# Cross attention's prologue for one batch, the other queries stacked inside the loop, and empty expert tiles moved to the front

### What does this kernel compute?

```python
x = x + cross(layernorm(x), ctx)      # 16 heads of 16; scores = Q K^T / 4
        # softmax over axis=1 of [b, i, j, h]: over the queries i, for each context row j
x = x + self_attention(layernorm(x))  # 16 heads of 64, cosine scores
x = x + experts(layernorm(x))         # argmax over 8 router logits; out = relu(h W1)^2 W2 of that expert
```

### What was edited?

Only batch 0's two token tiles pass through the whole prologue ahead of the loop. The other three batches are normalised, turned and projected there too (partly on GpSimd and ScalarE), but split on GpSimd in the loop's first iteration and stacked by DMAs in iterations 1 to 3. ScalarE takes over key copies and issues some loads and six of the twelve query sends. `wqkv` is loaded behind SyncE's loop, beside `wout`; the prologue's scratch moves to where they will lie. In the expert stage the three last tile numbers are processed first (`order`), `turn_rows` gets a branch on the tile's expert, and the fourth gather is issued ahead of the others.

```diff
 # SyncE
-            for m in range(MT):
-                send(m, m, 0)
-                sp.wait_ge(q_split, m + 1)
-                for r, (_, part) in enumerate(PAIRS):
-                    sp.dma_start(sb["q"][DK * r:DK * (r + 1), HM * m:HM * (m + 1), :], qp[:, m, part, :])\
-                        .then_inc(q_sent[m], 16)
-            sp.dma_start(sb["wqkv"][:, :, :], dram["wqkv"]).then_inc(sb["attn_in"], 16)
+            sp.sem_inc(k_sent[0], SENT // 2)
+            send(0, 0, 0, k_first)
+            for step, rows in ((1, (0, 3, 5)), (3, (1, 4)), (4, (2,))):
+                sp.wait_ge(qa_step, step)
+                for r in rows:
+                    stack_queries(sp, 1, r, 0, T, qa_sent[1])
+            send(1, 1, 0)
+            def stack_later(n, half):
+                for k in range(1, 4):
+                    with sp.If(n < k + 1):
+                        with sp.If(n > k - 1):
+                            sp.wait_ge(qb_step, QB_STEPS)
+                            for m in range(MT):
+                                stack_queries(sp, m, 2 * (k - 1) + half, T, B * T, qb_sent)
...
+                stack_later(n, 0)
...
+                stack_later(n, 1)
+            sp.wait_ge(x_biased, 1)
+            sp.dma_start(sb["wqkv"][:, :, :], dram["wqkv"]).then_inc(sb["attn_in"], 16)
             sp.dma_start(sb["wout"][:, :, :], dram["wout"]).then_inc(sb["attn_in"], 16)
 # GpSimd, in the loop
+                    with pool.If(n < 1):
+                        later_queries(slot)
+                        if slot == 2 * JC - 1:
+                            pool.wait_ge(bo_in, 16)
+                            nc.gpsimd.tensor_tensor(sb["x"][:, :, :], sb["x"][:, :, :],
+                                                    bo.unsqueeze(1).to_broadcast([P, TT, D]), ALU.add)\
+                                .then_inc(x_biased, 1)
 # ScalarE
+            act.wait_ge(qa_step, 1)
+            for r in (0, 3, 5):
+                stack_queries(act, 0, r, 0, T, qa_sent[0])
...
+            act.wait_ge(qa_step, 3)
+            for r in (1, 4):
+                stack_queries(act, 0, r, 0, T, qa_sent[0])
+            act.wait_ge(qa_step, 4)
+            stack_queries(act, 0, 2, 0, T, qa_sent[0])
 # TensorE
+            pe.wait_ge(qa_copied, MT)
+            for i in range(3):
+                pe.wait_ge(turned_out, 2 + i)
+                queries(i + 1, later_bank(i), qb_ready)
             pe.wait_ge(zeroed, 2)
+            pe.wait_ge(k_first, SENT // 2)
+            pe.wait_ge(qa_sent[0], 16 * len(PAIRS))
+            for u in range(2 * AHEAD):
+                if u == SRING - 1:
+                    pe.wait_ge(qb_copied, 1)
+                scores(u, u, 0, 0)
             pe.wait_ge(k_sent[0], SENT)
...
+                    with pe.If(n > NB - 2):
+                        pe.wait_ge(qb_sent, 16 * MT * len(PAIRS))
 # VectorE: batch 0 split in four operations over both halves
-            for m in range(MT):
-                split_queries(m)
-                copy_values(0, m, 0)
+            dve.wait_ge(qa_copied, MT)
+            f, r, p = qf[:, :, 0:T], qr[:, :, 0:T], qp[:, :, :, 0:T]
+            nc.vector.tensor_copy(p[:, :, 0, :], f).then_inc(qa_step, 1)
...
+            nc.vector.tensor_tensor(p[:, :, 2, :], r, p[:, :, 1, :], ALU.subtract).then_inc(qa_step, 1)
 # experts
-            for i in range(XS_RING):
-                gather(i)
+            gather(FRONT)
+            for i in range(XS_RING):
+                if i != FRONT:
+                    gather(i)
...
+            def turn_rows(i, e):
+                with pe.If(e < E):
+                    pe.wait_ge(xs_in[i % XS_RING], 16 * (i // XS_RING + 1))
...
+                    mm.then_inc(xt_ready, 1)
+                with pe.If(e > E - 1):
+                    pass_by().then_inc(xt_ready, 1)
...
                 if i < LAST:
-                    turn_rows(i + 1)
+                    turn_rows(i + 1, expert_of(i + 1))
...
-    order = np.arange(SLOT_TILES, dtype=np.float32)
+    order = np.array(list(range(SLOT_TILES - 1, SLOT_TILES - 1 - FRONT, -1)) + list(range(SLOT_TILES - FRONT)),
+                     np.float32)
```

More of the change, by code:

```diff
@@ L62 @@
 NOWHERE = 4096.0
+FRONT = 3
 CONST = {}
@@ L68, with layer_norm_vector @@
     CONST[_name] = (_at, _at + _size)
-def layer_norm_vector(dve, nc, x, out, stat, t0, t1, step, root, part=0):
+def layer_norm_vector(dve, nc, x, out, stat, t0, t1, step, root, part=0, upto=TT, stages=(1, 2)):
     var, std, inv, corr = (stat[:, t0:t1, i] for i in range(7, 11))
@@ L83, in link @@
         dve.wait_ge(step, base + k[0])
[L85 to L91, removed]
+    if 1 in stages:
+        for t in range(t0, t1):
+            last = nc.vector.bn_stats(stat[:, t, 0:6], x[:, t, :])
+        link(last)
+        for t in range(t0, t1):
+            last = nc.vector.bn_aggr(stat[:, t, 6:8], stat[:, t, 0:6])
+        link(last)
+        nc.vector.tensor_scalar(var, var, EPS, None, ALU.add).then_inc(step, 1)
+    if 2 not in stages:
+        return
     dve.wait_ge(root, part + 1)
-    k[0] += 1
-    assert k[0] == LN_VAR
+    k[0] = LN_VAR
     link(nc.vector.reciprocal(inv, std))
@@ L101, in layer_norm_vector @@
     assert k[0] == LN_INV
-    for t in range(t0, t1):
+    for t in range(t0, min(t1, upto)):
         nc.vector.tensor_scalar(out[:, t, :], x[:, t, :], stat[:, t, 6:7], stat[:, t, 9:10],
@@ L116, in layer_norm_root, with normalised @@
     nc.scalar.activation(stat[:, t0:t1, 8], stat[:, t0:t1, 7], ACT.Sqrt).then_inc(root, 1)
+def normalised(engine, x, out, stat, t):
+    return engine.tensor_scalar(out[:, t, :], x[:, t, :], stat[:, t, 6:7], stat[:, t, 9:10], ALU.subtract, ALU.mult)
 def turn_half(pe, nc, xn, banks, ident, half, turned):
@@ L162, in cross_attention @@
         inv = buf("inv", [P, 2, H])
-        early = sb["pj"][:, 3:7, :, :].rearrange("p e a d -> p (e a d)")
-        pr = early.rearrange("p (a h t) -> p a h t", a=2, t=T)
+        pr = sb["pj"][:, 3:7, :, :].rearrange("p e a d -> p (e a d)").rearrange("p (a h t) -> p a h t", a=2, t=T)
         oT = buf("oT", [P, NG, T])
[L167 to L171, removed]
+        late = sb["pj"][:, 0:3, :, :].rearrange("p e a d -> p (e a d)")
+        xnT = late[:, 0:TT * D].rearrange("p (k t) -> p k t", k=KT)
+        qf = late[:, TT * D:2 * TT * D].rearrange("p (m t) -> p m t", m=MT)
+        qr = late[:, 2 * TT * D:3 * TT * D].rearrange("p (m t) -> p m t", m=MT)
+        wq = sb["wout"][:, 0:KT, :]
+        bo = sb["wout"][:, KT, :]
         qp = buf("qp", [P, MT, PARTS, B * T], BF16)
         stat = buf("qstat", [P, TT, 11])
-        bq = buf("bq", [P, MT])
+        bq = buf("bq", [P, 2, MT])
         xn = sb["xn"]
@@ L178, in cross_attention @@
         pp = ctx.enter_context(nc.psum_tensor("pp", [P, BANKS, 2, D], F32))
-        x_in, wq_in, bo_in = sem("x_in"), sem("wq_in"), sem("bo_in")
+        x_in = [sem("x_in0"), sem("x_in1")]
+        wq_in, bo_in = sem("wq_in"), sem("bo_in")
         wk_in, wv_in, wo_in = sem("wk_in"), sem("wv_in"), sem("wo_in")
         ident_ready = sem("ident_ready")
-        ln_step, ln_root = sem("ln_step"), sem("ln_root")
+        lna_step, lna_root = sem("lna_step"), sem("lna_root")
+        lnb_step, lnb_root, lnb_high = sem("lnb_step"), sem("lnb_root"), sem("lnb_high")
+        bq_scaled = sem("bq_scaled")
         turned, turned_out = sem("turned"), sem("turned_out")
-        q_ready = sem("q_ready")
-        q_step, q_split = sem("q_step"), sem("q_split")
-        q_sent = [sem(f"q_sent{m}") for m in range(MT)]
+        qa_ready, qa_copied, qa_step = sem("qa_ready"), sem("qa_copied"), sem("qa_step")
+        qb_ready, qb_copied, qb_step = sem("qb_ready"), sem("qb_copied"), sem("qb_step")
+        qa_sent, qb_sent = [sem("qa_sent0"), sem("qa_sent1")], sem("qb_sent")
         x_biased = sem("x_biased")
@@ L198, in cross_attention @@
         k_sent = [sem("k_sent0"), sem("k_sent1")]
+        k_first = sem("k_first")
         s_ready = sem("s_ready")
@@ L208, in cross_attention, with later_bank, stack_queries @@
         SENT = 16 * MT * len(PAIRS)
+        QB_STEPS = 4 * MT
         block = ctx.enter_context(nc.Block())
+        def later_bank(i):
+            return (ps[:, SRING - 1, :, :], po[:, 0:2, :], po[:, 2:4, :])[i]
+        def stack_queries(eng, m, r, q0, q1, sent):
+            _, part = PAIRS[r]
+            eng.dma_start(sb["q"][DK * r:DK * (r + 1), HM * m:HM * (m + 1), q0:q1], qp[:, m, part, q0:q1])\
+                .then_inc(sent, 16)
         @block.sync
@@ L215, in load, with send @@
                 sp.dma_start(cT[:, parity, :, :], dram["ctxT"][bass.ds(c, 1), :, :, :]).then_inc(ctx_in[parity], 16)
-            def send(m, tile, parity):
+            def send(m, tile, parity, first=None):
                 for r, (part, _) in enumerate(PAIRS):
@@ L221, in send @@
                     sp.dma_start(ks[DK * r:DK * (r + 1), parity, HM * m:HM * (m + 1), :], kp[:, m, part, :])\
-                        .then_inc(k_sent[parity], 16)
```

(208 more changed lines are left out.)

### What did one profiled run look like?

How to read it: one execution, slowest core, us unless ns; L and a number is a source line. 1 busy time by engine, 2 the same in 40 slices (tenths; PEclk the granted TensorE clock), 3 DMA queues, 4 the chain that set the end, 5 groups by cost and what they waited for, 6 DMA issues and landing times. The chain is left out here.

```text
span 1423.8 us, 33368 instructions
## 1 busy us (share of the span) xinstructions
PE 1259.8 (88%) x9015; PEld 610.0 (43%) x9015; DVE 1051.7 (74%) x1944; ACT 1128.5 (79%) x4586; POOL 335.5 (24%) x365
## 2 busy tenths in 40 slices
PE   5299999989999999999998999998689898985995
PEld 3133333334333334433333433333346555563764
DVE  6188888888888887888888888888654747474223
ACT  1299999999999999999999999999565756461222
POOL 3022222222122221222222222222004224052221
PEclk9599999999999999999999999999999999997998
DMA  6945543545444553435544345434140000143110
GB/s 145 183 79 78 80 74 59 77 65 78 63 73 70 78 74 60 74 59 81 80 63 72 59 73 79 71 59 74 57 190 1 7 7 29 49 165 96 40 35 10
DMA packets 71211, 102.06 MB, mean 72 GB/s; under 512 B 8604, under 2 KB 61473, under 8 KB 68832
## 3 DMA queue, kind: packets, MB, share of 16 engines
q1 hardware_dynamic: 69216, 96.33, 37.2%
q0 software_dynamic: 1920, 4.99, 1.2%
HBM read 44.66 MB, written 4.06 MB: 34 GB/s over the span
## 5 line engine op out<-in xcount | busy, mean ns | idle before, releaser
L320 ACT ACTIVATE pj<-ps,nmax 128x256 f32<-128x256 f32 x2048 | 933.0, 1045 | 54.4 <-DVE nmax L511 54.3
L320 ACT ACTIVATION_READ_ACCUMULATOR pj<-ps,nmax 128x1 f32 x2048 | 870.2, 779 | 0.0
L511 DVE TENSOR_REDUCE nmax<-ps 128x2 f32<-128x512 f32 x1024 | 687.7, 688 | 145.9 <-PE ps L354 138.1
L354 PE MATMUL ps<-q_stacked,ks 96*128 (+1 forms) x2048 | 405.5, 281 | 93.3 <-ACT pj L320 30.1
L354 PEld LDWEIGHTS ps<-q_stacked,ks 96*128 96x128 bf16 x2048 | 134.3, 98 | 483.8 <-ACT pj L320 349.2
L364 PE MATMUL po<-pj,vs 128*32 128x256 f32 x4096 | 324.3, 392 | 4.7 <-POOL vs L280 4.7
L280 POOL TENSOR_TENSOR vs<-pj,inv 128x256 f32<-128x256 f32 x128 | 79.4, 620 | 630.5 <-DVE inv L517 609.0
L338 PE MATMUL pp<-cT,wk 128*128 128x256 f32 x512 | 161.1, 400 | 10.1 <-DMA bv<-bv_dram 9.6
L343 PE MATMUL pp<-wv,cT 128*128 128x256 f32 x512 | 154.8, 385 | 0.0
L364 PEld LDWEIGHTS po<-pj,vs 128*32 128x32 f32 x4096 | 82.5, 108 | 110.7 <-issue 97.9
L728 POOL TENSOR_TENSOR spr<-spr,sinv 128x512 f32<-128x512 f32 x64 | 66.5, 1039 | 188.1 <-DVE sinv L986 188.1
(11 more groups left out here) (154 smaller groups left out, 990.6 us busy)
## 6 DMA issues: line engine op xcount, KB each, us to landing
ks<-kp SPq DMA_DIRECT2D x384, 128.0 KB, 4.4
cT<-ctxT_dram SPq DMA_DIRECT2D x32, 512.0 KB, 3.3
fc<-fc_dram SPq DMA_DIRECT2D x8, 1024.0 KB, 12.5
pj<-pj_dram SPq DMA_DIRECT2D x2, 2048.0 KB, 7.8
q_stacked<-qp SPq DMA_DIRECT2D x12, 256.0 KB, 14.2
pj<-wqkv_dram SPq DMA_DIRECT2D x1, 3072.0 KB, 31.8
pj<-pj_dram SPq DMA_DIRECT2D x1, 3072.0 KB, 9.9
x<-x_dram SPq DMA_DIRECT2D x1, 1024.0 KB, 5.6
```

The source lines that it names most:

```text
L320: last = nc.scalar.activation(pr[:, par, h, :], ps[:, (2 * g + half) % SRING, i, :], ACT.Exp, bias=nmax[:, par, h:h + 1], accum_out=total[ ...
L354: mm = nc.tensor.matmul(ps[:, local % SRING, i, :], ks[:, parity, h, P * (jt % JC):P * (jt % JC + 1)], sb["q"][:, h, bass.ds(q0, T)], star ...
L511: nc.vector.tensor_reduce(nmax[:, jt % 2, 2 * hp:2 * hp + 2], ps[:, local % SRING, :, :], AX.X, ALU.max, negate=True).then_inc(max_ready, 1)
```

### How fast was the old version?

| what | value |
|---|---|
| median of three runs | 1424.86 us (1423.38 to 1425.76) |
| the profiled execution: its own time, its span | 1425.58 us, 1423.8 us |
| PE, ScalarE, VectorE, GpSimd busy | 1259.8, 1128.5, 1051.7, 335.5 us |
| `ks` sends: 384 of 128 KB | median 4.4 us from issue to landing |
| `q_stacked` sends: 12 of 256 KB | 14.2 us |
| `wqkv` load: one of 3072 KB | 31.8 us |
| real expert tiles (96 matmuls at L1252, 8 each) | 12 of 15 |

### Did it help?

Change in run time: -0.63%.

The changed kernel takes 1415.16 us (median of four runs, 1414.08 to 1417.85) against 1424.47 us before (four runs too): a ratio of 0.9937 with a 95% interval of 0.992 to 0.9954, 9.3 us less. The profiled execution has a span of 1413.6 us.

A forecast was written before the change was run, and what follows sets the result against it. ScalarE's exponentials were taken to set the main loop's pace. From 1424.9 us, 29 saved at the loop's start, 2 given back in the loop and 7 lost in the expert stage made about 1405 us, range 1395 to 1414.

The forecast's parts named there:

- the expert stage: Whole expert stage, tail, front and real tiles together: forecast to end about 7 us later (0 to 12).
- The loop's earlier start: Start of the main loop: in effect at 34.5 us instead of 63.4, about 29 us saved (24 to 33).
- 2 us given back in the loop: Main loop: tests and waits added to 16 iterations, and later queries' work on GpSimd, cost 2 us.
- The tail: End of the expert stage: about 10.5 us of empty tiles leave it.
- the front: Experts' numbers to first real hidden matmul: about 15 empty steps of some 1.1 us delay it, 11 us lost.
- 0.6 us in each real tile for the added load, 7 us: Expert stage's later tiles: one more load each, between short transposes, costs 0.6 us in each of 11 tiles, 7 us.

### Why was the prediction wrong?

The change removed 9.3 us where 20 had been forecast, because the expert stage gave back 12.9 us (forecast 7) and batch 1 waited some 5 us for its queries: with the old expert stage and the new prologue the kernel took 1402.25 us, against 1415.16 with both and some 1424.5 with neither. Nearly all of the 12.9 us is one thing, the register load and the two branches added to `turn_rows`, the step that transposes a tile's rows on TensorE: with them taken out again, and all else as changed, the kernel took 1404.24 us, 10.9 us less. The two terms that were put too small, 12.7 us against 7 in the real tiles and 7.2 against 2 in the loop, are 10.9 us together; what was missing of the forecast is 10.2 (1415.16 against 1405).

- **The loop's earlier start, forecast at 29 us: right.** Counted without the stop after the first eight exponentials, its start moved from 63.4 to 34.15 us, 29.3 us. One batch's queries are sent from 17.27 us on and the first scores start at 33.01; before, four batches' queries went out from 29.64 us on, beside keys and the 3 MB load, and the scores went on at 65.83, when the last of them had landed. What the fewer bytes and the moved load are each worth no run separates.
- **2 us given back in the loop: wrong, 7.** The prediction spread small costs over 16 iterations, and on balance those are nil: batches 1 to 3 take 714.8 us, 714.9 before. It passed over the deadline that the change creates: the other batches' queries are stacked piece by piece through iteration 3, and batch 1's first scores stand at that iteration's end. The last piece is issued at 262.4 us, behind the keys, TensorE stands still for 5.2 us and then runs for 7 us at a granted clock of 0.69 on average. With that piece sent half an iteration earlier the wait goes, the clock stays at 1.00, the first batch ends 7.1 us earlier in the trace, and the kernel takes 1410.57 us.
- **The tail: right; the front: nearly.** The three empty tiles take 10.6 us less at the end (forecast 10.5), and at the front, between the experts' numbers and the first real hidden matmul, 12.5 us more (forecast 11). With the empty tiles put last again, and the new branch kept, the kernel took 1415.99 us: the new order gains nothing that shows against 1415.16.
- **0.6 us in each real tile for the added load, 7 us: the step that failed most.** The mechanism held, but the cost was nearly twice as large: ten of the twelve real tiles have a hole of about 1 us, 10.6 us in all, and from the first real hidden matmul to the end of the last real output the stage takes 12.7 us more (115.5 against 102.8). Without load and branches that stretch is back at 102.6 us.

The size could have been estimated from the trace of before, where the loads of the other steps show the same median of 302 ns. A step's bill stands in the rows of TensorE's sequencer (PEldq), here of the changed kernel: L1418 loads an expert's number into a register, L1365 and L1373 are the two tests of `turn_rows` (counts, durations in ns as least/median/most, first and last start):

```profile
L1418 PEldq TENSOR_LOAD <-expert_int x75: 296/302/539, 1275.3 to 1402.9; - x75
L1418 PEldq FUSED_REGOPS  x75: 146/151/169, 1275.8 to 1403.2; - x75
...
L1365 PEldq COMPARE_BRANCH  x15: 68/68/233, 1276.1 to 1387.6; - x15
...
L1373 PEldq COMPARE_BRANCH  x15: 73/213/228, 1276.4 to 1387.8; - x15
```

The load's 0.30 us, its register operations' 0.15 and the two branches' 0.07 and 0.21 are 0.73 us, and an empty step took 1.05 us or a little more from one matmul to the next. The prediction counted 0.6 us of such a step, which takes the other 0.5 as hidden by queued work. But `turn_rows` gives TensorE 0.22 us of work and `turn_hidden` (the transposes of the hidden values) before it 0.88, and the second half of `hidden` behind them already had such a step of its own. An estimate from these numbers: two steps of 1.05 us against 1.10 us of work leave 1.0 us uncovered, which is the hole; one step against the same work leaves none, and before, `hidden` followed `turn_rows` with hardly a gap. With the load alone put back, TensorE's waits of this kind came to 6.8 us, against 11.9 with load and branches and 1.5 without either, so by that trace the load is a little over half of the cost and the branches the rest; the time of that kernel, 1417.74 us, does not bear this out.

The Trainium skill (DMA: Bandwidth & Descriptors, Latency and other measured facts) gives about 600 ns as the floor of a `tensor_load`; the loads here, of one number from a tile in SBUF, took 302 ns, half of that, and the measured figure is the one used above. The Trainium skill (Advanced Engine Details and Errata, Control Flow Timing) has a compare-and-branch at about 108 ns; these rows show 68 ns for the one that falls through in a real tile and 213 for the one that jumps, one below and one above it.

Still open: what fills the end of the 5.2 us at batch 1's start, as the DMA engines have nothing left to move from 268.6 us on and TensorE's next matmul starts at 271.43; and why the kernel with the load alone took 1417.74 us, although its expert stage was 2.7 us shorter than the changed kernel's. Of that second gap the traces show a part: 3.0 us of self attention, where the changed kernel's profile was the one with the higher clock (0.92 against 0.80 early in that stretch), and 1.8 us up to the end of the loop (996.6 against 994.8 us), for which no cause was found.

### What carries over to other kernels?

Before work on an engine's path is put under a branch on a loaded register, add up the sequencer's own rows (here 0.73 us, and 1.05 us a step from matmul to matmul) and compare them with the work queued ahead of it: where short transposes follow one another, as here, nearly the whole step shows. Moving steps that are bound by issue from the end of a pipeline to its front gains only what they overlap there, and here that was nothing that showed: 10.6 us left the end and 12.5 came back at the front. When work is deferred into a loop, find its first reader and place the last piece well ahead of it, since here the stall was paid once in waiting (5.2 us) and again in the clock (0.50 for some 3.6 us behind it).

### What did the runs show of the hardware that was not expected?

TensorE's register load from a tile took 0.30 us (295 to 557 ns in these runs), a compare-and-branch 0.07 us when it fell through and 0.21 when it jumped. After a stop of 5.2 us the granted clock averaged 0.69 over the following 7 us, and with the stop removed the clock stayed at 1.00 and the first batch ended 7.1 us earlier, more than the stop itself. The same code can also get a different clock in one profile than in the next: self attention's stretch took 280.4 us where the clock averaged 0.92 early in it, and 283.1 to 283.5 where it averaged 0.80.
